# Reordering the prologue of a two-layer graph network kernel, and four operand buffers for its tiles 16 to 19

### Which function is being tuned?

```python
h = relu(layernorm(x))
x = x + (adj @ (h @ W + b)) / adj.sum(-1, keepdims=True)          # layer 0
h = relu(layernorm(x))
q, k, v = h @ Wq.T + bq, h @ Wk.T + bk, h @ Wv.T + bv
w = adj * exp(q @ k.T)
x = x + (w / w.sum(-1, keepdims=True)) @ v                        # layer 1
```

### What does the change do?

On POOL the first inverse root of layer 1's layernorm (`rstd_x1(0, 0)`) goes ahead of `adj_lo(11)`, and `adj_lo(18)` goes two places up. On ACT the rounding of g (`g_split(0, 1)`) goes ahead of `adj_hi(16)`, and `adj_hi(18)` goes two places up. On DVE both first `layer0_end` calls and tile 12's transpose go ahead of `rest_of_m`, `g_rest(0, 1)` goes ahead of tile 17's transpose and `h0_split(1, 0)` behind it, and tile 18's transpose goes ahead of `h0_split(1, 1)`. Tiles 16 to 19 take operand buffers 0, 1, 2, 3 where they took 2, 3, 2, 3, so `adj_hi(18)` waits for 15 finished aggregations and not for 17. PE's program is unchanged.

```diff
--- before.py
+++ after.py
@@ -255,7 +255,7 @@
             return tile.rearrange("p (k x) -> p k x", k=QT)[:, :, 2 * R * j:2 * R * j + 2 * R]
 
         def adj_buf(n):
-            return n % 4 if n < TILES else 2 + n % 2
+            return n % 4 if n < TILES + 4 else 2 + n % 2
 
         def score_bank(b, t):
             return (bank_s[:, :], agg[:, 0], agg[:, 1])[t % 3] if b == B - 1 else bank_s[:, :]
@@ -438,9 +438,10 @@
                 adj_lo(n)
             for pair in range(4):
                 add_b0(0, pair)
-            for n in range(8, 12):
+            for n in range(8, 11):
                 adj_lo(n)
             rstd_x1(0, 0)
+            adj_lo(11)
             rstd_x1(0, 1)
             adj_lo(12)
             adj_lo(13)
@@ -452,9 +453,9 @@
             add_bv(0, 0)
             adj_lo(17)
             add_bv(0, 1)
+            adj_lo(18)
             rstd_x1(0, 2)
             add_b0(1, 0)
-            adj_lo(18)
             rstd_x1(0, 3)
 
             for b in range(B):
@@ -503,7 +504,7 @@
 
             def adj_hi(n):
                 act.wait_ge(a_t_ready, n + 1)
-                act.wait_ge(ah_done, max(n - 3, 0) if n < TILES else n - 1)
+                act.wait_ge(ah_done, max(n - 3, 0) if n < TILES + 4 else n - 1)
                 act.activation(hi[:, adj_buf(n)], a_t[:, n % RING], ACT.Copy).then_inc(a_hi_ready, 1)
 
             def h0_hi_first(r):
@@ -600,8 +601,8 @@
             side_hi(("z", 0, 1))
             row_sums(0, 6)
             h0_relu(1, 0)
+            g_split(0, 1)
             adj_hi(16)
-            g_split(0, 1)
             h0_relu(1, 1)
             side_hi(("v", 0, 0))
             side_hi(("v", 0, 1))
@@ -609,9 +610,9 @@
             side_hi(("v", 0, 2))
             side_hi(("v", 0, 3))
             row_sums(0, 7)
+            adj_hi(18)
             h0_relu(1, 2)
             h0_relu(1, 3)
-            adj_hi(18)
             row_sums(1, 0)
             h0_relu(1, 4)
 
@@ -865,10 +866,10 @@
             g_rest(0, 0)
             for n in range(8, 12):
                 transpose_tile(n)
-            rest_of_m()
             layer0_end(0, 0)
             layer0_end(0, 1)
             transpose_tile(12)
+            rest_of_m()
             transpose_tile(13)
             rest_of_wv()
             transpose_tile(14)
@@ -880,16 +881,16 @@
             side_lo(("z", 0, 1))
             stats_x(1, 4, 8)
             transpose_tile(16)
+            g_rest(0, 1)
+            transpose_tile(17)
             h0_split(1, 0)
-            transpose_tile(17)
-            g_rest(0, 1)
             for r in range(QT):
                 side_lo(("v", 0, r))
+            transpose_tile(18)
             h0_split(1, 1)
             invert_sums(0, 1)
             layer0_end(0, 2)
             h0_split(1, 2)
-            transpose_tile(18)
             layer0_end(0, 3)
             h0_split(1, 3)
```

### What did one profiled run look like?

One profiled execution on the slowest core, in us unless ns is written; L12 is line 12 of the kernel. 1 busy time (PEld: TensorE's weight loads), 2 busy tenths in 40 slices (PEclk: granted clock), 3 DMA queues, 4 the chain that ended last, 5 costly groups with the idle time before them and its releaser, 6 DMA issues.

```text
span 717.3 us, 12497 instructions
## 1 busy us (share of the span) xinstructions
PE 699.8 (98%) x4230; PEld 621.6 (87%) x4230; DVE 453.9 (63%) x1132; ACT 474.7 (66%) x864; POOL 461.5 (64%) x429
## 2 busy tenths in 40 slices
PE   5988999999999999999999999999999999999997
PEld 5876898989888898888988888898898989888897
DVE  6987666756756666666766756676666754735432
ACT  5577776676776667676676676767776676745443
POOL 5968667576675666567676667766667575653443
PEclk9999999999999999999999999999999999999999
DMA  9995654256541566434662555525755145200101
GB/s 214 254 222 136 161 144 131 48 133 162 146 120 39 138 148 161 104 86 119 144 179 63 117 134 146 134 59 118 184 140 134 42 111 126 81 9 1 30 21 39
DMA packets 99711, 83.93 MB, mean 117 GB/s; under 512 B 8768, under 2 KB 91968, under 8 KB 99648
## 3 DMA queue, kind: packets, MB, share of 16 engines
q1 hardware_dynamic: 98464, 82.35, 47.8%
q10 hardware_dynamic: 1184, 0.79, 0.4%
HBM read 74.71 MB, written 8.39 MB: 116 GB/s over the span
## 4 chain that ended last, share of the span: by engine, by line
PE 92%; ACT 2%; DVE 2%; issue 1%; SPq 1%; POOL 1%; DMA 1%; DVEq 0%; ACTq 0%
PE att L936 8%; PE att L934 8%; PE att L935 8%; PE agg L934 8%; PE agg L936 8%; PE agg L935 8%; PE bank_s L934 7%; PE bank_s L936 7%; PE bank_s L935 7%; PE bank_t L934 6%; PE bank_t L936 6%; PE bank_t L935 6%; PE bank_t L1112 2%; ACT h L534 1%; DMA xs<-in_x_dram 1%
## 5 line engine op out<-in xcount | busy, mean ns | idle before, releaser
L466 POOL TENSOR_TENSOR lo<-pf,hi 128x512 fp32r<-128x512 f32 x128 | 166.0, 1297 | 187.0 <-ACT hi L639 186.9
L401 POOL TENSOR_TENSOR lo<-a_t,hi 128x512 fp32r<-128x512 f32 x124 | 160.3, 1295 | 6.9 <-ACT hi L507 5.6
L906 DVE TENSOR_TENSOR pf<-bank_s,a_t 128x512 f32<-128x512 f32 x118 | 81.4, 690 | 103.7 <-ACT bank_s L626 103.0
L936 PE MATMUL att<-v_hi,lo 128*128 128x258 f32 x512 | 144.5, 282 | 0.0
L934 PE MATMUL att<-v_hi,hi 128*128 128x258 f32 x512 | 144.4, 282 | 0.0
L935 PE MATMUL att<-v_lo,hi 128*128 128x256 f32 x512 | 144.2, 282 | 0.0
L626 ACT ACTIVATE bank_s<-bank_s,gk 128x512 f32<-128x512 f32 x118 | 77.9, 660 | 87.7 <-PE bank_s L936 86.6
L639 ACT ACTIVATE hi<-pf 128x512 fp32r<-128x512 f32 x128 | 80.8, 631 | 65.1 <-DVE pf L906 61.2
L935 PEld LDWEIGHTS att<-v_lo,hi 128*128 128x128 f32 x512 | 96.6, 189 | 4.2
L934 PEld LDWEIGHTS att<-v_hi,hi 128*128 128x128 f32 x512 | 96.4, 188 | 4.2
L934 PE MATMUL agg<-hi,h_hi 128*128 128x512 f32 x240 | 95.7, 399 | 2.5 <-POOL lo L401 2.5
(11 more groups left out here) (181 smaller groups left out, 1456.1 us busy)
## 6 DMA issues: line engine op xcount, KB each, us to landing
rows<-in_adj_dram SPq DMA_DIRECT2D x124, 256.0 KB, 4.7
nat<-in_adj_dram SPq DMA_DIRECT2D x240, 128.0 KB, 2.7
xs<-in_x_dram SPq DMA_DIRECT2D x60, 128.0 KB, 4.2
out_dram<-xs SPq DMA_DIRECT2D x60, 128.0 KB, 2.4
rows<-in_adj_dram SPq DMA_DIRECT2D x6, 128.0 KB, 3.9
xs<-in_x_dram SPq DMA_DIRECT2D x4, 64.0 KB, 2.8
xs<-in_x_dram ACTq DMA_DIRECT2D x4, 64.0 KB, 3.1
rows<-in_adj_dram ACTq DMA_DIRECT2D x2, 128.0 KB, 3.5
```

The costliest lines, as they stand in the source:

```text
L401: pool.tensor_tensor(lo[:, adj_buf(n)], a_t[:, n % RING], hi[:, adj_buf(n)], ALU.subtract).then_inc(a_lo_ready, 1)
L466: pool.tensor_tensor(lo[:, w], pf[:, t % 2], hi[:, w], ALU.subtract).then_inc(p_lo_ready, 1)
L906: dve.tensor_tensor(pf[:, t % 2], score_bank(b, t), a_t[:, (TILES * b + t) % RING], ALU.mult).then_inc(p_ready, 1)
L936: return pe.matmul(dst, l_lo, r_hi, start=False, stop=stop)
```

### How fast was the old version?

| what | value |
|---|---|
| time, median of 3 runs | 719.14 us |
| time of the profiled execution | 719.07 us |
| its span in the profile | 717.3 us |
| granted TensorE clock | 0.999 |
| busy over the span: PE, DVE, ACT, POOL | 98%, 63%, 66%, 64% |
| busy from 49 to 66 us: PE, DVE, ACT, POOL | 12.91, 14.81, 15.06, 13.84 of 17.00 us |
| busy from 66 to 80 us: PE, DVE, ACT, POOL | 14.00, 7.93, 10.42, 12.40 of 14.00 us |

### What happened to the run time?

About level: a run takes 0.21% less time than it did.

The changed kernel takes 717.52 us, the median of 16 runs (716.85 to 717.82), beside 718.99 us for the kernel before on the same chip (16 runs, 718.64 to 719.46). The ratio is 0.9979 with a 95% interval of 0.9972 to 0.9986: it is faster by 1.47 us, or 0.2%. The profiled execution took 717.26 us with a span of 715.5 us. About 0.35 us of the 1.8 us between the two spans are no work of the change: VectorE's inversion of the first row sums, ahead of everything that the diff moves, started at 26.89 us before and at 26.54 us here (the first row is of the kernel before, the second of the changed one).

The account below looks back on a forecast made before the run. PE was taken to bound the kernel behind the prologue. A 0.4 us earlier start and 0.71 us less idle time on DVE, carried on to tile 19's aggregation, gave about 1.35 us: 719.14 to 717.8 us, range 716.9 to 718.6.

Parts of the forecast that it names:

- the earlier start: DVE's almost gapless run up to the first weights was to start 0.4 us earlier.
- VectorE's stretch: DVE's run up to the first weights was to keep all its work and lose 0.71 us of idle time.
- PE's gain before 66 us reaches the end nearly whole: Behind the prologue PE is busy 632.44 of 637.30 us, so its gain before 66 us should reach the end nearly whole.
- The earlier power of the layernorm and layer 0's end ahead of M's rest: Ahead of h: rests of M and tile 11 leave the path, saving 0.4 us of PE's 0.81 us wait.
- g rounded about 2 us earlier, and PE's 1.13 us wait gone: At v: g is rounded once tile 15 is aggregated, its rest is ready when PE ends v; 1.13 us go.
- Tile 18's rest ready in time, and the 1.77 us wait gone: At the first scores: tile 18, two places up without the buffer wait, has its rest before they end; 1.77 us go.
- The weights 1.1 us earlier and a new wait of some 2 us: Before the second scores: first weights near 60.7 us, PE there by 58.6, so it waits some 2 us anew.
- The danger named, that VectorE's small operations are stretched by POOL: Overlapping POOL and DVE work stretches DVE's small operations (0.85 against 0.17 us), weights come later, and it ends slower at 719.8 us.

### Why was the prediction right, and where two of its terms were wrong?

The forecast was 717.8 us with a range of 716.9 to 718.6 us, and 717.52 us were measured. The sum was right to 0.12 us (1.35 forecast, 1.47 measured), but two of its terms were off, in opposite directions: the earlier start was worth 0.08 us and not 0.4, and VectorE's stretch lost 1.35 us and not 0.71. That the two errors nearly cancel is luck.

The main cause of the outcome is that VectorE's run of work from tile 16's transpose to the first attention weights became 1.35 us shorter, 12.69 to 11.34 us, since in this kernel PE cannot go on with the second scores before those weights. A delay of 1.45 us put right ahead of the weights in the changed kernel lengthened PE's wait for them from 1.46 to 2.91 us and brought the time to 718.94 us, near the 719.22 us of the kernel before. In seven kernels the change of this stretch goes with the change of the time:

| kernel | tile 16's transpose to first weights, us | against before, us | time against before, us |
|---|---|---|---|
| before | 12.69 | | |
| h's part alone | 12.70 | +0.01 | +0.12 |
| g's part alone | 12.34 | -0.35 | -0.15 |
| tile 18's part alone | 12.73 | +0.04 | -0.03 |
| g's and tile 18's parts | 11.31 | -1.38 | -1.33 |
| changed, buffers of before | 11.77 | -0.92 | -1.03 |
| changed, two operations more | 12.77 | +0.08 | -0.28 |
| changed | 11.34 | -1.35 | -1.47 |

(h's part is the earlier power and layer 0's end ahead of M's rest, g's part the rounding and rest of g moved up, and tile 18's part its transpose, rounding and rest moved up together with the four operand buffers. The first two columns come from one profile of each kernel, the last from medians; the intervals of the last are about 0.6 us to either side. With the buffers of before, the -1.03 us is of all eleven runs; without the four of a lower clock it is -1.30 us.)

VectorE's own work is not all that ended there. ScalarE's exponential of the first scores, which the weights read, ended in the kernel before 0.03 us ahead of their start (60.44 + 0.63 = 61.07 us), and in the changed kernel 0.66 us ahead (58.66 us). Tile 18's earlier transpose did this, as ScalarE reaches the exponential behind its rounding of that tile. In the kernel before, POOL's rest of tile 18, VectorE's addition that ends with it, and the exponential:

```profile
59.26 1.28 POOL L401 TENSOR_TENSOR lo<-a_t,hi 128x512 fp32r<-128x512 f32 x1
```

```profile
59.71 0.85 DVE L750 TENSOR_SCALAR ve<-mv 128x2 f32<-128x2 f32 x1
```

```profile
60.44 0.63 ACT L626 ACTIVATE bank_s<-bank_s,gk 128x512 f32<-128x512 f32 x1
```

The exponential in the changed kernel:

```profile
58.03 0.63 ACT L627 ACTIVATE bank_s<-bank_s,gk 128x512 f32<-128x512 f32 x1
```

- **That PE's gain before 66 us reaches the end nearly whole: right.** PE is busy 630.63 of the last 635.50 us after the change, and the table's last two columns agree. From the inversion of the first row sums, tile 19's aggregation starts 1.60 us earlier (65.54 - 26.89 = 38.65 us before, 63.59 - 26.54 = 37.05 us after), and by the medians 1.47 us reach the end.
- **The earlier power of the layernorm and layer 0's end ahead of M's rest, 0.4 us: wrong.** This step failed. From the inversion of the first row sums to the first transposes of h it is 38.30 - 26.89 = 11.41 us before and 37.87 - 26.54 = 11.33 us after, a gain of 0.08 us, and with this part alone the kernel took 719.21 us beside 719.09. The forecast took the 0.65 us of M's rest and the 1.26 us of POOL's rest of tile 11 off the path to h, and counted 0.4 us of it as time saved. In fact VectorE came to its addition of two values while POOL was in a rest of a tile: the addition took 0.81 us (32.27 to 33.08 us) instead of 0.34, and POOL's rests ended at 33.06 us. The next one took 0.44 us instead of 0.17. What was saved ahead was waited away behind. The first of these additions, before and after:

```profile
33.10 0.34 DVE L750 TENSOR_SCALAR ve<-mv 128x2 f32<-128x2 f32 x1
32.27 0.81 DVE L751 TENSOR_SCALAR ve<-mv 128x2 f32<-128x2 f32 x1
```

- **g rounded about 2 us earlier, and PE's 1.13 us wait gone: right.** The rounding started at 47.29 us where it started at 49.68, of which 0.35 us are no work of the change, and the wait is gone.
- **Tile 18's rest ready in time, and the 1.77 us wait gone: right, but neither wait is the gain.** With tile 18's part alone that wait went too, a wait of 1.56 us for the weights stood in its place, and the kernel took 719.06 us beside 719.09.
- **The weights 1.1 us earlier and a new wait of some 2 us: right in mechanism, wrong in size.** The forecast counted 0.4 us of an earlier start and 0.71 us of idle time, and some 0.3 us more behind the weights, up to tile 19's aggregation. The start brought 0.08 us, and the way from the weights to tile 19's aggregation 0.17 us (65.54 - 61.10 = 4.44 us before, 63.59 - 59.32 = 4.27 us after). The stretch lost the 0.71 us of idle time and 0.64 us besides: 0.37 us in one addition (0.85 to 0.48 us), 0.22 us between the starts of the last rest of h and of the weights (0.55 to 0.33 us), which had waited for the exponential, and small terms that nearly cancel. PE's new wait is 1.46 us.
- **The danger named, that VectorE's small operations are stretched by POOL:** it did happen, in the changed kernel at h (0.81 us), in a rest of h at 50.40 us (0.61 us) and in an addition at 55.92 us (0.30 us), but the whole change avoids the dearest cases behind h. That is also why the parts don't add up. With g's part alone VectorE met POOL's work in a rest of h (0.95 us) and in an addition (0.83 us), waited for the exponential, and the kernel took 718.94 us beside 719.09. With g's and tile 18's parts those two took 0.38 and 0.48 us, and the kernel took 717.76 us. With only the buffers of before put back, POOL's rest of tile 18 had to wait 0.32 us for its rounding, and an addition that took 0.30 us in the changed kernel met it and took 0.66.

The collisions are seen in where operations end, in several kernels; no run takes one of them out alone, so their share in the 1.03 us between g's part alone and the two parts together is read from rows and not shown by a time.

### What carries over to other kernels?

Follow the wait to the engine that would hold the consumer next: here the longest wait of PE (1.77 us) was worth nothing alone, as VectorE's weights came no earlier without it (12.73 us from tile 16's transpose, 12.69 before). Two moves can be worthless singly and worth 1.33 us together, so try them as a pair before either is dropped. Count an operation moved on VectorE as saved only after looking at what POOL runs at its new place.

### What did the runs show of the hardware?

**Some small VectorE operations wait for the end of a POOL operation, and POOL's grow beside them.** With tile 18's part alone, a rest of h of 128 x 256 (0.38 us in the changed kernel) took 1.08 us. VectorE, then POOL:

```profile
54.27 1.08 DVE L668 TENSOR_TENSOR h_lo<-hf,h_hi 128x256 fp32r<-128x256 f32 x1
```

```profile
53.76 1.31 POOL L415 TENSOR_TENSOR xs<-xs,bv_all 128x512 f32<-128x512 f32 x1
```

POOL's addition ended at 55.07 us, and the rest 0.28 us later. In the changed kernel both start at 53.39 us; the rest takes its 0.38 us, and POOL's addition is the one that takes longer, 1.55 us instead of 1.31:

```profile
53.39 1.55 POOL L415 TENSOR_TENSOR xs<-xs,bv_all 128x512 f32<-128x512 f32 x1
```

Not every operation does this. The two statistics of 128 x 256 took 0.75 us beside POOL's rest in the changed kernel (from 54.85 us) and 0.75 us with POOL all but idle in the kernel before (from 55.58 us).

The Trainium skill says in "SBUF — State Buffer", section "SBUF: two separate sides", that VectorE and GpSimd share a port pair as an exclusive lock, "not a bandwidth split", held for a whole instruction by whichever starts first, where VectorE's operation runs in a two-port mode or has two inputs in SBUF. The rest of h has two inputs, and the rows agree: with tile 18's part alone it began second and ended after POOL's addition. In the changed kernel the starts are equal to 0.01 us, so which began first can't be read, and POOL's addition ended last.

**PE's clock fell behind a wait of 2.67 us, and did not behind one of 2.91 us.** With g's part alone PE stood idle for 2.67 us up to 60.70 us. The stretches around it (length; busy time of PE, PEld, DVE, ACT and POOL; granted clock; DMA share; GB/s):

```profile
58.00:60.00 2.00, 0.04 (x1) 0.00 (x0) 1.89 (x8) 2.00 (x5) 2.00 (x3) 1.00 0.02 4
60.00:62.00 2.00, 1.30 (x3) 1.15 (x4) 1.83 (x5) 2.00 (x5) 1.56 (x3) 0.56 0.00 0
62.00:64.00 2.00, 2.00 (x7) 1.55 (x7) 2.00 (x3) 2.00 (x5) 1.28 (x2) 0.59 0.15 44
64.00:66.00 2.00, 1.92 (x11) 1.45 (x10) 0.49 (x2) 1.57 (x4) 2.00 (x3) 1.00 1.00 261
```

The granted clock was 0.56 and 0.59 from 60 to 64 us, most of it at the lower level (1.2 GHz), and 1.00 again from 64 us: tile 18's aggregation took 63.40 - 60.70 = 2.70 us, where the kernel before, at the full 2.4 GHz, took 62.15 - 60.68 = 1.47. Here it cost little, as PE would have waited for tile 19's rest anyway, whose aggregation started at 65.58 us. With VectorE delayed PE stood idle for longer, 2.91 us up to 62.44 us, and the clock stayed at 1.00:

```profile
60.00:62.00 2.00, 0.00 (x0) 0.00 (x0) 1.93 (x5) 0.62 (x2) 1.55 (x2) 1.00 0.00 0
62.00:64.00 2.00, 1.56 (x6) 1.05 (x6) 2.00 (x4) 1.58 (x3) 0.87 (x1) 1.00 0.00 0
```

So the length of the wait alone does not tell when the clock falls. The profile of the kernel before has a 1.77 us wait and full clock. The changed kernel's longest wait in this stretch is 1.46 us, and its mean clock was 0.998 or more in all 16 runs. The Trainium skill says in "TensorE: Matmul & The Clock Gate", section "Part 1: The HAM clock gate", that the gate is set by how busy PE has been recently. The fall right behind the 2.67 us wait fits; why the 2.91 us wait had none stays open. That the slower runs with the buffers of before (0.995) and with VectorE delayed (0.994 and 0.995) lost time to the same fall is likely, but none of them was traced.
